# Starting every larger SBUF tile at a multiple of 64 bytes in a fused adaLN, memory-attention and mixture-of-experts kernel

## The edit

All tiles that the kernel reserves go through a counter of units of 32 bytes. Where a tile has at least 128 bytes for each partition and the count so far is odd, a pad tile of 32 bytes is reserved ahead of it. No instruction is added or removed.

Counted in units of 32 bytes from the first tile, the tiles before lie as follows. `last_row` has 5136 bytes, 161 units, so that `last_index`, `w1T`, `w2T`, `pair` and the first tiles of each stage are 32 bytes off a multiple of 64. In the memory stage `wqk`, `wv`, `w2n`, `xm`, `xT`, `qT`, `kT` and `v` are off, and `prob` and all behind it (`oT`, `e`, `eT`, `gp`, `dz`, `h`, `raw`) are on one. In the token stage `linT`, `wgT`, `s1T` and `s2T` are off; `xT`, `swaT`, `h2`, `om`, `g1`, `g2`, `x`, `x2`, `hm` and `hT` are on one. In the expert stage `w1_1`, both `w2`, `x1` and `x3` are off; `early`, `xT`, `sil`, `gT`, `yT` and `y` are on one.

```diff
--- before.py
+++ after.py
@@ -123,10 +123,35 @@
         dve.wait_ge(done, calls * RSQRT_OPS + k + 1)
 
 
+UNIT = 32
+LINE = 64
+
+
+class Lines:
+
+
+    def __init__(self, nc):
+        self.nc, self.units = nc, 0
+
+    def __call__(self, where, name, shape, dt):
+        units = -(-math.prod(shape[1:]) * (2 if dt == BF16 else 4) // UNIT)
+        if units * UNIT >= 2 * LINE:
+            self.even(where, name)
+        self.units += units
+        return where.enter_context(self.nc.sbuf_tensor(name, shape, dt))
+
+    def even(self, where, name):
+
+        if self.units * UNIT % LINE:
+            self.units += 1
+            where.enter_context(self.nc.sbuf_tensor(name + "_pad", [P, UNIT // 4], F32))
+
+
 def shared_buffers(nc, ctx, inner):
+    lines = Lines(nc)
 
     def sb(where, name, shape, dt=F32):
-        return where.enter_context(nc.sbuf_tensor(name, shape, dt))
+        return lines(where, name, shape, dt)
     return {
         "mod": sb(ctx, "mod", [P, 6, D]),
         "ident": sb(ctx, "ident", [P, P]),
@@ -155,8 +180,10 @@
 
 def memory_stage(nc, T, buf, psum, S):
     with ExitStack() as ctx:
+        lines = Lines(nc)
+
         def sb(name, shape, dt=F32):
-            return ctx.enter_context(nc.sbuf_tensor("a_" + name, shape, dt))
+            return lines(ctx, "a_" + name, shape, dt)
 
         def split(name, shape):
             return sb(name + "_high", shape, F32R), sb(name + "_low", shape, F32R)
@@ -215,6 +242,7 @@
         eT = split("eT", [P, DC, P])
 
         with ExitStack() as at_first:
+            lines.even(at_first, "a_raw")
             raw = [at_first.enter_context(nc.sbuf_tensor(f"a_raw{i}", [P, HID], F32))[:] for i in range(8)]
         dzs = [split(f"dz{p}", [P, HID]) for p in range(2)]
         hsp = [split(f"h{p}", [P, HID]) for p in range(2)]
@@ -1089,8 +1117,10 @@
 
 
 def token_stage(nc, ctx, T, buf, psum, S):
+    lines = Lines(nc)
+
     def sb(name, shape, dt=F32):
-        return ctx.enter_context(nc.sbuf_tensor("b_" + name, shape, dt))
+        return lines(ctx, "b_" + name, shape, dt)
 
     def split(name, shape):
         return sb(name + "_high", shape, F32R), sb(name + "_low", shape, F32R)
@@ -1850,8 +1880,10 @@
 
 
 def expert_stage(nc, ctx, T, buf, held, psum, S, B):
+    lines = Lines(nc)
+
     def sb(name, shape, dt=F32):
-        return ctx.enter_context(nc.sbuf_tensor("c_" + name, shape, dt))
+        return lines(ctx, "c_" + name, shape, dt)
 
     mod, ident = buf["mod"], buf["ident"]
     w1 = [buf["early"][:, 0:DC * 2 * FFN].rearrange("p (k f) -> p k f", k=DC), sb("w1_1", [P, DC, 2 * FFN])]
```

## The computation

```python
h = _layernorm(x) * (1 + ca) + sa
# attention part, x_in = [mem; h]
out_swa = _swa(x_in, wq, wk, wv, wo)                    # window 128, 4 heads
grads = grad(0.5 * sum((_mlp(w1, b1, w2, b2, x_in) - out_swa) ** 2))
upd = (1 - alpha) * p - theta * g                       # of w1, b1, w2, b2
out_mem = _mlp(*upd, x_in)
merged = sigmoid(out_swa @ lin1.T) * out_swa + sigmoid(out_mem @ lin2.T) * out_mem
x = x + ga * merged
h = _layernorm(x) * (1 + cb) + sb
# expert part
shared_out = _swiglu(h, shared_w1, shared_w2)           # 256 -> 2*768 -> 256
gates = softmax(h @ wg.T); w, idx = top_k(gates, 8); w = w / sum(w)
buf = rows of h by expert and rank                      # (64, 160, 256)
hh = einsum('ech,efh->ecf', buf, expert_w1); x1, x2 = split(hh)
out = einsum('ecf,ehf->ech', x1 * silu(x2), expert_w2)
x = x + gb * (shared_out + weighted sum of out over each token's experts)
```

## Where the time went without the edit

| | before |
|---|---|
| device time, median of 3 runs | 1949.8 us (1949.53 to 1949.85) |
| span of the profiled execution | 1947.9 us |
| TensorE busy (matmul) | 1899.4 us, 98% |
| TensorE weight load busy | 1693.5 us, 87% |
| VectorE busy | 1046.4 us, 54% |
| ScalarE busy | 829.4 us, 43% |
| GpSimd busy | 934.5 us, 48% |
| DMA | 233.83 MB, mean 120 GB/s |
| share of PE in the chain that ended last | 58% |

### One profiled run, no edit

The page is one execution under the profiler, slowest core; times in us unless marked ns, Lnnn a source line. Parts: engine busy times, 40 slices in busy tenths (PEclk is TensorE's granted clock), DMA queues, the critical chain, the costliest instruction groups (busy, mean ns, idle before and its releaser), DMA issues.

```text
span 1947.9 us, 35918 instructions
## 1 busy us (share of the span) xinstructions
PE 1899.4 (98%) x12384; PEld 1693.5 (87%) x12384; DVE 1046.4 (54%) x2262; ACT 829.4 (43%) x1661; POOL 934.5 (48%) x667
## 2 busy tenths in 40 slices
PE   7999999999999999999999999889999999999998
PEld 5888888888888887688777887789999999999998
DVE  7877777777777776776667777311221221212211
ACT  6666666666666665553354443111111111211211
POOL 5666666566666662056656666462222222222222
PEclk9999999999999999999999999889999999999999
DMA  6211111111111102121001110567778787787785
GB/s 220 68 37 34 36 33 36 35 45 41 36 36 33 53 11 94 46 75 54 23 23 44 44 33 1 183 177 252 249 258 265 244 272 255 251 273 246 266 266 152
DMA packets 104279, 233.83 MB, mean 120 GB/s; under 512 B 20676, under 2 KB 84891, under 8 KB 96032
## 3 DMA queue, kind: packets, MB, share of 16 engines
q1 hardware_dynamic: 79648, 220.48, 32.4%
q0 software_dynamic: 24576, 12.69, 4.4%
HBM read 194.56 MB, written 78.45 MB: 140 GB/s over the span
## 4 chain that ended last, share of the span: by engine, by line
PE 58%; another core or an unknown queue 1%; DVE 1%; issue 0%; ACT 0%; POOLq 0%; ACTq 0%; POOL 0%; DVEq 0%
PE bank L1870 32%; PE bank L82 19%; PE bank L1149 4%; PE bank L2046 1%; PE bank L2009 1%; PE bank L1647 1%; DVE b_h_low L1429 0%; DVE early L1526 0%; POOLq L2081 0%; DVE c_gT L1965 0%; DVE b_g L1513 0%; DVE b_g L1515 0%; ACT early L1332 0%; ACT b_h_high L1326 0%
## 5 line engine op out<-in xcount | busy, mean ns | idle before, releaser
L1965 DVE TENSOR_TENSOR c_gT<-bank,c_sil 128x480 f32<-128x480 f32 x128 | 84.2, 658 | 559.3 <-PE bank L1870 516.0
L1847 POOL DMA_INDIRECT slots<-b_row,b_index x224 | 249.9, 1116 | 197.8 <-issue 116.3
L1986 POOL DMA_INDIRECT out_rows<-c_y,c_x x96 | 134.2, 1398 | 341.3 <-DMA out_rows<-c_y,c_x 213.7
L1870 PE MATMUL bank<-c_gT,c_w 128*128 128x160 f32 x1536 | 226.9, 304 | 12.4 <-DVE c_gT L1965 10.5
L1870 PEld LDWEIGHTS bank<-c_gT,c_w 128*128 128x128 f32 x1536 | 214.1, 192 | 14.1 <-DVE c_gT L1965 9.3
L1870 PE MATMUL bank<-c_xT,early 128*128 128x160 f32 x1536 | 221.8, 301 | 1.5 <-issue 0.9
L1870 PE MATMUL bank<-c_xT,c_w 128*128 128x160 f32 x1536 | 219.2, 299 | 0.0
L1870 PEld LDWEIGHTS bank<-c_xT,early 128*128 128x128 f32 x1536 | 213.8, 192 | 1.5 <-issue 1.4
L1870 PEld LDWEIGHTS bank<-c_xT,c_w 128*128 128x128 f32 x1536 | 211.4, 190 | 0.0
L1942 ACT ACTIVATE c_sil<-bank 128x480 f32<-128x480 f32 x128 | 73.0, 570 | 287.5 <-PE bank L1870 275.3
L439 POOL TENSOR_TENSOR last_row<-last_row,a_e 128x256 f32<-128x256 f32 x33 | 54.4, 1648 | 129.4 <-DVE a_e L695 127.7
(11 more groups left out here) (317 smaller groups left out, 4940.0 us busy)
## 6 DMA issues: line engine op xcount, KB each, us to landing
c_w<-in_e2T SPq DMA_DIRECT2D x64, 768.0 KB
c_w<-in_e1T SPq DMA_DIRECT2D x32, 1536.0 KB
early<-in_e1T SPq DMA_DIRECT2D x31, 1536.0 KB
slots<-a_fill SPq DMA_DIRECT2D x16, 642.0 KB
c_x<-slots SPq DMA_DIRECT2D x48, 200.6 KB
a_x_in<-in_x SPq DMA_DIRECT2D x32, 128.0 KB, 2.0
xT_tiles<-a_xT SPq DMA_DIRECT2D x32, 128.0 KB
swaT_tiles<-a_swaT SPq DMA_DIRECT2D x32, 128.0 KB
```

Source lines behind the costliest of these rows:

```text
L1847: pool.indirect_dma_start(out=T["slots"], out_offset=bass.IndirectOffsetOnAxis(ap=index[:, t, k:k + 1], axis=0), in_=row[:, t, :], in_offs ...
L1870: return nc.tensor.matmul(out, lhsT, rhs, start=first, stop=last, skip_group_check=True)
L1965: dve.tensor_tensor(flat(gT[p][:, g * H:(g + 1) * H, :]), psum[2 + 2 * g][:, 0:H * CAP], flat(sil[:, g * H:(g + 1) * H, :]), ALU.mult).the ...
L1986: pool.indirect_dma_start(out=T["out"], out_offset=bass.IndirectOffsetOnAxis(ap=token, axis=0), in_=y[q % 2][:, h, :], in_offset=None, bou ...
```

## Measured

The kernel needs nearly the same time, 0.28% less.

The kernel took 1944.1 us (median of 7 runs, 1941.47 to 1946.76) against 1949.8 us before (median of 7 runs, 1946.91 to 1951.47). The ratio is 0.9972, with a 95% interval of 0.9962 to 0.9982: 0.28% faster, 5.7 us. The forecast was 1937 us with a range from 1932 to 1950 us. The sign was right, and less than half of the forecast gain came.

The account below looks back on a forecast made before the run. The prediction took TensorE to bound the kernel nearly everywhere. Savings of 10.5 us and 2.3 us, together 12.8 us on its queue, gave a forecast of 1937 us, 0.65% faster, with a range of 1932 to 1950 us.

Parts of the forecast that it names:

- TensorE sets the time: First and second stage: TensorE is busy 300.00 and 298.73 of 300 us; padding effects on other engines should not reach the end.
- The cause read from the groups: Split matmuls: operands differing in their offset from 64-byte lines cost about 6 ns at 512 columns, 4 ns at 256.
- the five rows: Matmul times: a_h/a_e 389 ns, a_dz/a_xm 397, shared expert's up projection 396, down projection 281, w2T/pair 277.
- the forecast's rule: Matmuls run faster when both operands have the same offset from 64-byte lines, both on or both off.
- The sum of 12.8 us: TensorE's queue: 10.5 us from 1752 matmuls at 6 ns plus 2.3 us from 576 at 4 ns.
- all five terms: Mismatched groups: a_w2n 396, a_dz 396, b_s1T 576, b_h against w2T 384 matmuls at 6 ns; b_s2T 576 at 4 ns.
- Nothing moves in the expert stage: Expert stage: no change, as aligned early takes 301 ns and c_w, off the line, 299, both plain f32.
- The other side: Whole kernel: 6 ns belong to group order or banks, a stage-change wait grows; 1950 us, no change (within 0.2%: chance 0.22).

## Afterwards

### Why the forecast had the sign right and the size wrong

**The main cause.** The time from one split (float32r) matmul to the next depends on the distance, modulo 256 bytes, between the start addresses of its stationary and its moving operand. With 512 columns it does not depend on whether either lies on a 64-byte line: run alone with both tiles moved together by 0, 32, ... 224 bytes, a matmul took 226.7 or 226.8 ns each time. The groups at 226 to 227 ns in the kernels had distances of 0, 256, 512 and 768 modulo 1024, so no period longer than 256 bytes is seen. The padding brought one large group, the up projection of the shared expert (566 gaps inside the group), from distance 32 to 0, and it fell from 135.0 to 131.7 us: 3.3 of the 5.7 us measured. The down projection of the shared expert (256 columns) came from distance 32 to 64 and fell from 73.0 to 71.5 us. Two more groups moved between two slow distances and gave 0.6 and 0.4 us. With one pad of 32 bytes in the kernel before, which gave the two projections these distances while all their operands stayed 32 bytes off the lines, the up projection took 131.7 us and the kernel was 0.2% faster (ratio 0.9980, 0.9970 to 0.9989). With all larger tiles on lines and only the up projection's operands set to distance 64, the group took 135.1 us again. The order of the matmuls and their banks are the same in all these kernels, so neither can be the cause.

**TensorE sets the time: right.** It was busy for 300.00 of 300 us in the memory stage and 298.73 of 300 in the token stage before, and time taken from the large groups of the token stage came out as time. That the sum of the four groups' gains (5.8 us) meets the kernel's (5.7) is in part chance. In the memory stage the gradient of w1 gained 0.6 us, but other products took longer, and four tiles of the loop fell only from 87.76 to 87.73 us, about 0.2 us for all 33 tiles. Compared matmul by matmul, the profiled execution of the changed kernel gained 4.9 us in the token stage, beside 1.8 us of another cause told below: 3.1 in the up projection, 1.5 in the down projection and 0.4 in the product of `w2T` with `b_h2`.

**The cause read from the groups: wrong.** The forecast saw that `a_h` against `a_e` took 389 ns and `a_dz` against `a_xm`, built alike, 397. It took the difference for that between "both on a multiple of 64" and "offsets that differ modulo 64". Both readings fit the five rows from which it was drawn: the mismatched groups were at distances 32 and 96, all slow, and the others at 0, or at 64 with 256 columns. Other rows of the kernel before already spoke against it, groups whose two operands were both 32 bytes off:

```profile
L82 PE MATMUL bank<-a_wv_low,a_xT_high 128*128 128x256 f32 x66 | 18.7, 284 | 0.0
L82 PE MATMUL bank<-a_wv_high,a_xT_low 128*128 128x256 f32 x66 | 18.6, 282 | 0.0
...
L82 PE MATMUL bank<-w1T_low,a_xT_high 128*128 128x512 f32 x132 | 52.2, 395 | 0.0
```

By the forecast's rule these should have taken 277 and 389 ns. The first two are at distance 128, and from start to start they took 119 ns, where `pair` with `w2T`, at distance 64, took 114. The third is at distance 192 (228.7 ns from start to start where nothing waited, against 227.1 for `a_h` with `a_e`). The distances 64, 128 and 192 are those which a rule modulo 64 calls equal to 0. There the rule fails: matmuls with 512 columns run alone took 226.7 ns at distance 0 and 233.3 and 233.4 ns at 64 and 128.

**The sum of 12.8 us: all five terms came out smaller, three of them near nothing.** The up projection was forecast at 3.5 us (576 times 6 ns) and gave 3.3. The down projection was forecast at 2.3 us (576 times 4 ns) and gave 1.5. Its price was right in this execution: away from waits the matmuls followed each other at 118.2 ns before and 114.4 ns after. But in the changed kernel some 15 of them ran at the lower level of the granted clock, 213 to 218 ns apart (just after 1196 us; the mean granted clock from 900 to 1200 us was 0.99, and 1.00 before). TensorE had waited 0.5 and 1.2 us shortly ahead of them; in the kernel before it waited 0.2 and 1.2 us there and the clock did not fall. This cost 1.6 us, and a wait of 0.8 us behind them was gone in return. The gradient of w1 (`a_dz`) was forecast at 2.4 us and gave 0.6, its distance going from 96 to 64. The product of `w2T` with `b_h2` was forecast at 2.3 us and gave 0.4, from 160 to 128. The product with `a_w2n` was forecast at 2.4 us and gave 0.1, from 32 to 64. The last three are where the forecast gain went: their offsets were made equal modulo 64 and not modulo 256. When pads brought `a_dz` and `b_h2` to distance 0 as well, both fell to 86.6 us (from 88.2 and 88.4 in the changed kernel), and the kernel took 1940.59 us, 0.44% less than before (ratio 0.9956, 0.9942 to 0.9970).

**"Nothing moves in the expert stage": right in its steady part.** Its matmuls are plain f32. (The rows that the forecast read for it, 301 and 299 ns, are matmuls with weights from the two tiles, and not loads.) In 400 us of it there are 3038 matmuls before and after, the lead of the changed kernel stays at 6.2 to 6.3 us from 1314 us to 1888 us, and run alone plain f32 took 135.8 ns with the moving tile at 0 and at 32.

**The other side, that nothing changes: not what happened.** It supposed that the 6 ns between the groups belonged to their order or their banks and not to offsets. They were due to offsets, by another rule.

**What the profile of one execution adds to this.** The profiled executions differ by 6.2 us (1947.9 and 1941.7 us), and some of that is not the change's. Just after 750 us, where the first stage ends and TensorE has done small products with one column and then waited for over 2 us, the granted clock falls to its lower level (1.2 of 2.4 GHz) for a moment. The mean of the window, before:

```profile
750.00:800.00 50.00, 46.03 (x202) 35.33 (x201) 29.41 (x41) 27.23 (x40) 3.02 (x9) 0.93 0.33 112
```

and in the changed kernel:

```profile
750.00:800.00 50.00, 46.03 (x210) 35.49 (x209) 31.00 (x50) 29.27 (x43) 2.53 (x9) 0.97 0.35 118
```

The first products of the token stage, `w1T` with `pair`, whose distance is 192 in both kernels, took 24.9 us before and 23.2 after, 1.7 us less: 13 of them were 426 or 427 ns apart before, and 6 after, where the others take about 230. In the kernel before with one pad of 32 bytes, which had the gain of the up projection, they took 24.7 us. So this 1.7 us goes with the clock of one execution. At the change to the expert stage, where TensorE waits for VectorE and for loads, the changed kernel lost 0.9 us of its lead in this execution, and the kernel with one pad gained 1.5 us. Why these differ from one execution to the next was not tried.

### What to carry to other kernels

When a queue of split or float32r matmuls keeps TensorE full, compare the start-to-start time of groups of the same shape. If they differ, tabulate the distance between the two operands modulo 256, and not each tile's own alignment. For 512 columns a pad that brings the distance to 0 took 4 to 6 ns off each matmul of the kernel here; for 256 columns the best distance was 64. A difference between groups that two rules explain equally well is a reason to look for the group on which the rules part, before a sum is made from it. Here such groups stood in the trace of the kernel before.

### What the runs showed of the hardware that was not expected

- A float32r matmul of 128 by 128 weights and 512 columns follows the one before it after 226.7 ns at distance 0, 228.8 ns at 192 and 233.3 to 234.3 ns at the six other distances. All eight common offsets of both tiles give 226.7 or 226.8 ns. The Trainium skill (TensorE: Matmul & The Clock Gate, Back-to-back issue gap) states N / 2.4 + 2.5 ns for an isolated warm matmul of N columns, an estimate of 216 ns for 512 columns, and about 131 ns for each matmul of a stream of weight loads and matmuls. The runs here are such a stream, of float32r, and the measurement decides: every distance lies above both figures.
- With 256 columns the order is another: 113.3 ns at distance 64, 119.9 ns at 0 and 120.0 ns at 160. The kernel agrees: `pair` with `w2T`, at distance 64 in both kernels, has a median of 114 ns before, with both tiles 32 bytes off a line, and 113 ns after.
- With 256 columns the distance does not settle everything. The down projection runs once in each of the 8 chunks. At distance 32 every chunk had a mean of 118.1 to 118.3 ns (gaps under 170 ns). At distance 64, with the same addresses in all chunks of a kernel, a chunk had either 113.6 to 114.5 or 117.2 to 117.9 ns: all eight at the fast level in the changed kernel, but three of eight in the kernel before with one pad. At distance 192 and 512 columns the product of `w1T` with `pair` had 233.3 ns in the first chunk before and 229.0 to 229.3 ns in the others (gaps under 260 ns). At distance 0 no such second level was seen: the up projection had 227.2 to 227.6 ns in every chunk of the changed kernel. What sends a chunk to one level or the other stays open.
- The matmuls alternate between fixed values, such as 235 and 232 ns in the up projection before, and 227, 226, 227 after, instead of scattering. What in the chip makes the distance count stays open. All starts here were multiples of 32 bytes.
